# Decay factors of a recurrent layer kept in a PSUM bank for the scans, with the group norm's halves moved to other banks

## The chip, the cores and the metric

The kernel runs on the 8 cores of one Trainium2 chip. Every core works on 8 of the 64 samples, and no core talks to another. The metric is the device time of the slowest core in microseconds (us), as the median of several executions of the whole program.

## What is computed

Four layers follow one another on x (64 samples x 64 tokens x 256 channels): layer 0 is a cross-attention with 8 heads over channels, layer 1 a recurrent mixer with 32 heads of 8 channels, layer 2 a transformer block, layer 3 a small cross-attention. The change is in layer 1 alone. Cut to what it touches, with k, v, r, g and w projections of the same input:

```python
w = time_decay + jnp.tanh(xw @ decay_w1) @ decay_w2
w = jnp.exp(-jnp.exp(w)).reshape(B, L, H, S)          # the decay factors
def step(s, inp):
    k_l, v_l, w_l, r_l = inp
    a = k_l[..., :, None] * v_l[..., None, :]
    out = jnp.einsum('bhs,bhst->bht', r_l, faaaa * a + s)
    s_new = a + w_l[..., None] * s                    # the recurrence over tokens
    return (s_new, out)
_, outs = jax.lax.scan(step, s0, seq)
gm = jnp.mean(y, axis=-1, keepdims=True)
gv = jnp.mean((y - gm) ** 2, axis=-1, keepdims=True)
y = ((y - gm) * jax.lax.rsqrt(gv + EPS)).reshape(B, L, C) * gn_w + gn_b
x = x + y * g @ Wo.T
```

## The kernel before

A core's 8 samples are two groups of 4 (group 0 and group 1). A group's activations are 128 partitions (channels) x 256 columns (4 samples x 64 tokens), twice, for 256 channels; everything is fp32. The order of each engine's work is written out by hand: every engine has streams (generators that yield after each step), and a string in `TURNS` says which stream takes the next step. `M` and `N` are layers 1 to 3 of group 0 and of group 1, the small letters are steps of layer 0. Layer 0 of group 1 runs interleaved with layer 1 of group 0, and layer 1 of group 1 with the end of layer 1 and the attention of group 0. Each engine takes its instructions strictly in that order; waits are on semaphores that count steps.

PSUM has 8 banks of 128 x 512 fp32. Group g has four of them, `R[g][0]` to `R[g][3]`. Layer 0 has a bank `ptp` for its transposed probabilities, which in group 1 is the only one for them.

Layer 1 of a group, with the lines of the kernel before:

- TensorE (PE) projects k, the decay's logits, v, r and g (L691) into `R[g][0]`, `R[g][3]`, `R[g][1]`, `R[g][2]`, `R[g][3]`; ScalarE (ACT) copies them out (L1126; g by a Tanh, L1204, semaphore `eg`). The decay takes two exponentials: L1189 writes `e1 = exp(logit)`, and L1194, twice 128 x 252, writes `wsh = exp(-e1)` one token later, so that `wsh` at token l is the factor of token l-1. Its first token is zero, which GpSimd (POOL) wrote at the start (L1335): the scan then starts anew in each sample.
- VectorE (DVE) forms r*faaaa*k (L1643), PE sums it by heads into `R[g][0]` (L816), DVE multiplies this with v into `ybon` (L1655, semaphore `bonus`) and finishes the gate (L1658).
- Eight rounds k = 0 to 7, each over 2 of 16 state rows: PE spreads v over the channels into `R[g][1 + k % 2]` (L830), DVE multiplies by k into `av` (L1668), DVE runs two scans over 4 x 64 columns, state = wsh * state + av, in place in `av` (L1679), POOL multiplies the pair by r (L1385). DVE's order is outer(0), outer(1), scans(0), outer(2), scans(1), and so on. PE gathers four rounds at a time into `R[g][3]` (L844), and DVE adds `ybon` (L1686).
- Group norm: PE centres the two halves into `R[g][0]` and `R[g][2]` (L852), ACT squares them (L1207, L1210), PE takes the means into `R[g][1]` (L869), ACT takes the root (L1214), DVE scales (L1700, L1704) and multiplies (L1711, L1715), PE projects with Wo (L707).

Layer 0 of group 1, which is around the change: PE writes scores (L583), DVE takes their maximum (L1512), ACT exponentiates with row sums (L1112), DVE inverts the sums (L1519), POOL scales the probabilities (L1352), PE transposes them into `ptp` (L602), ACT or DVE copies them out (L1126 as `pt`, L1526), PE multiplies them with v (L618). The next L602 waits for the copy before it, as there is one `ptp`:

```python
pe.wait_ge(*at(g, "l0_P", 8 * n + h + 1))
...
else:
    pe.wait_ge(*turned(g, n, h - 1))
```

Of the kernel before, what the change touches and what calls it, by code (L numbers as in the profile page):

```python
# [34 lines left out]
ALU = mybir.AluOpType  # L35
# [3 lines left out]
P = 128  # L39
# [4 lines left out]
G = 4  # L44
# [32 lines left out]
for _name, _t, _n in (("l0_q", 4, 128), ("l0_k", 4, 64), ("l0_v", 4, 128), ("l0_o", 4, 64),  # L77
# [37 lines left out]
    dech_p=1, dech=1, decw_p=1, decw=1, rkv_p=4, rkv=3, eg=1, silu=1,  # L115
# [51 lines left out]
        "fqfeeeweeeqteeeeeetweeqtyeeeeetewyeeqeeteeeewteyeteqeeeteetyweetqteeteeteetwtyeetMMqMtteeMeettMeeytweeMMtqMMeeMtetetteetwyeetteett"  # L167
        "tyNNNMMNMNNNMNNMMNMMMMMNNMNMMMMMMNMNNMMNNNMMMMNNMMNNNNNNMNNMMNNMMNMMMMMNNNNNNMMNMNNNMNMNNMNNNNNNNMNMNMNN"
# [18 lines left out]
def program(nc, x, ctx, mask_self, mask_cross, cols_d, rows_d, wts_d, out):  # L187

    with ExitStack() as es:
# [29 lines left out]
        def on(g, name):  # L219

            return sem[name][g % len(sem[name])]

        def at(g, name, k):

            return on(g, name), max(0, k if name in OWN else g * PER[name] + k)
# [32 lines left out]
        def w(name, t=0):  # L258

            o, _, n = WTS[name]  # L260
            o += t * n
            return fold_w[:, o:o + n] if o < N_FOLD else wts[:, o - N_FOLD:o - N_FOLD + n]
# [30 lines left out]
        def per_group(name, *shape):  # L293

            return [sb(f"{name}{g}", *shape) for g in range(NG)]
# [18 lines left out]
        wsh = per_group("wsh", CT, G, L)  # L314
# [164 lines left out]
        def _(pe):  # L479
# [263 lines left out]
            def layer1(g):  # L743
# [104 lines left out]
                def group_mean(t):  # L848

                    pe.wait_ge(*at(g, "bonus", 1))  # L850
                    pe.wait_ge(*at(g, "wkv_y", t + 1))
                    mm(R[g][2 * t][:, 0:TOK], w("center8"), yc[g][:, t, :], start=True, stop=True).then_inc(on(g, "gn_p"), 1)  # L852
# [14 lines left out]
                for q in range(CT * PAIRS):  # L867
                    r = slice(2 * H2 * q, 2 * H2 * (q + 1))
                    last = mm(R[g][1][r, 0:P], w("mean8")[:, 0:2 * H2], gq[g][:].rearrange("p a b -> p (a b)")[:, q * P:(q + 1) * P], start=True, stop=True)  # L869
# [188 lines left out]
        def _(act):  # L1058
# [111 lines left out]
            def layer1(g):  # L1170
# [19 lines left out]
                last.then_inc(act_step, 1)  # L1190

                act.wait_ge(act_step, steps.next())
                for t in range(CT):
                    last = A(wsh[g][:, t, :, 1:L], e1[g][:, t, :].rearrange("p (b l) -> p b l", l=L)[:, :, 0:L - 1], ACT.Exp, scale=-1.0)  # L1194
# [10 lines left out]
                yield  # L1205
                act.wait_ge(*at(g, "gn_p", 1))
                A(gq[g][:, 0, :], R[g][0][:, 0:TOK], ACT.Square).then_inc(on(g, "gsq"), 1)  # L1207
# [6 lines left out]
                A(gq[g][:, 0, 0:P], R[g][1][:, 0:P], ACT.Sqrt, bias=eps[:], scale=1 / 16).then_inc(on(g, "grs"), 1)  # L1214
# [112 lines left out]
        def _(pool):  # L1327
# [5 lines left out]
            pool.memset(twos[:], 2.0)  # L1333
            for g in range(NG):
                pool.memset(wsh[g][:, :, :, 0:1], 0.0)  # L1335
                pool.memset(p3[g][:], 0.0)
                last = pool.memset(vbd[g][:], 0.0)
# [75 lines left out]
        def _(dve):  # L1413
# [212 lines left out]
            def layer1(g):  # L1626
# [43 lines left out]
                def scans(t, j):  # L1670

                    yield
                    dve.wait_ge(*at(g, "wkv_a", 4 * t + j + 1))

                    if t == 0 and j == 0:
                        dve.wait_ge(*at(g, "decw", 1))
                    for i in range(2):
                        s = av[g][:, t, 2 * j + i].rearrange("p b l -> p (b l)")
                        V.tensor_tensor_scan(s, wsh[g][:, t].rearrange("p b l -> p (b l)"), s, 0.0, ALU.mult, ALU.add).then_inc(on(g, "wkv_s"), 1)  # L1679
# [19 lines left out]
                for t in range(CT):  # L1699
                    last = V.tensor_scalar(yc[g][:, t, :], R[g][2 * t][:, 0:TOK], col("gn_w", t), None, ALU.mult)  # L1700
# [234 lines left out]
```

## Time and profile before

| | us |
|---|---|
| median of three executions | 382.82 (382.72 to 383.76) |
| the profiled execution: device time | 383.54 |
| the same: span of its slowest core (core 6) | 381.8 |
| the same: spans of the 8 cores | 376.4 to 381.8 |

The profiled execution lies 0.7 us above the median, and its device time 1.7 us above its span. The page shows for each engine its busy time, and the chain of waits: the work that ended last, followed back from the last instruction to whatever released each step. A timeline lists one engine's instructions in order of time, with its idle time and the releaser in brackets; x2 at the end of a row means two instructions that follow one another, and a duration of such a row is from the start of the first to the end of the last.

### The profile page before, as it was taken

Reading aid. Unit: us, or ns where it says so; the run is one execution under the profiler, and the core shown is the slowest. Engines: PE = TensorE matmul, PEld = TensorE weight load, DVE = VectorE, ACT = ScalarE, POOL = GpSimd, SP = SyncE. Lnnn points to the kernel's source line nnn. Section 1 sums busy time; section 2 is a strip of 40 time slices with the busy share of each in tenths; the row PEclk is TensorE's granted clock in tenths of the full one; section 3 lists DMA queues with packets and bytes.
Section 4 is the critical chain, followed back from the end, with each engine's and each line's share of the span. In section 5 each row is a group of like instructions: output and inputs, shape, how many; then the busy total and the mean of one; then the engine's idle time right before and its main releaser. Section 6 shows DMA issues by size and latency. Waiting matters only on the chain.

```text
span 381.8 us, 6658 instructions; the slowest of 8 cores (376.4 to 381.8 us)
## 1 busy us (share of the span) xinstructions
PE 332.6 (87%) x2472; PEld 231.2 (61%) x2472; DVE 246.4 (65%) x552; ACT 178.1 (47%) x504; POOL 134.2 (35%) x136
## 2 busy tenths in 40 slices
PE   0999999998869999999878989478988798999994
PEld 0865565554445566765535777256667676778872
DVE  2347687784733665488975669988559866762543
ACT  1155665756354855653424423055145723834532
POOL 3123646534424273464823304570007503300000
PEclk9999999999987999999996999869699999999998
DMA  7999630000000000000000000000000000000001
GB/s 162 349 316 322 121 79 3 0 3 3 27 0 2 1 2 0 2 1 3 0 2 0 0 2 1 2 0 2 0 2 2 1 4 0 2 2 0 0 2 55
DMA packets 8145, 14.03 MB, mean 37 GB/s; under 512 B 3505, under 2 KB 7217, under 8 KB 7474
## 3 DMA queue, kind: packets, MB, share of 16 engines
q1 hardware_dynamic: 8114, 13.61, 12.2%
q8 instruction: 20, 0.33, 0.3%
q14 instruction: 11, 0.09, 0.1%
HBM read 13.08 MB, written 0.52 MB: 36 GB/s over the span
## 4 chain that ended last, share of the span: by engine, by line
PE 62%; DVE 22%; ACT 7%; issue 4%; POOL 2%; DMA 2%; SPq 0%; DVEq 0%; ACTq 0%; POOLq 0%
PE bank L583 8%; PE bank L602 7%; PE bank L691 6%; PE bank L707 6%; PE bank L618 6%; DVE av L1679 6%; PE bank L982 4%; PE bank L1007 4%; DVE nm L1512 2%; PE bank L555 2%; PE bank L567 2%; PE bank L673 2%; PE bank L955 2%; DMA fold_w<-in_wts_dram 2%; PE bank L719 2%
## 5 line engine op out<-in xcount | busy, mean ns | idle before, releaser
L1352 POOL TENSOR_TENSOR p<-p,rs 128x512 f32<-128x512 f32 x64 | 66.2, 1053 | 81.8 <-DVE rs L1519 81.8
L1112 ACT ACTIVATE p<-bank,nm 128x256 f32<-128x256 f32 x128 | 59.2, 474 | 48.4 <-DVE nm L1512 45.8
L1512 DVE TENSOR_REDUCE nm<-bank 128x2 f32<-128x512 f32 x64 | 42.1, 682 | 28.7 <-PE bank L583 28.5
L602 PE MATMUL bank<-wts,p 128*128 128x128 f32 x256 | 41.1, 287 | 9.6 <-POOL p L1352 4.8
L602 PEld LDWEIGHTS bank<-wts,p 128*128 128x128 f32 x256 | 28.1, 143 | 30.4 <-POOL p L1352 15.0
L583 PE MATMUL bank<-c_d,q 64*128 64x256 f32 x256 | 38.7, 424 | 1.4 <-ACT p L1112 1.2
L618 PE MATMUL bank<-pt,v 128*64 128x256 f32 x256 | 35.1, 396 | 1.4 <-ACT pt L1126 0.8
L1369 POOL TENSOR_TENSOR rstd<-ve,nhalf 128x2 f32<-128x2 f32 x10 | 7.0, 702 | 76.4 <-DVE ve L1596 76.3
L583 PEld LDWEIGHTS bank<-c_d,q 64*128 64x128 f32 x256 | 24.3, 199 | 10.2 <-issue 7.8
L1679 DVE TENSOR_TENSOR_SCAN av<-wsh,av 128x256 f32<-128x256 f32 x32 | 29.9, 974 | 0.0
L1526 DVE COPY pt<-bank 128x512 f32<-128x512 f32 x32 | 21.6, 683 | 11.1 <-PE bank L602 9.2
L1385 POOL TENSOR_TENSOR av<-av,kvrg 128x512 f32<-128x512 f32 x16 | 21.1, 1321 | 17.7 <-DVE av L1679 17.7
L1112 ACT ACTIVATION_READ_ACCUMULATOR p<-bank,nm 128x1 f32 x128 | 26.1, 204 | 0.0
L1126 ACT ACTIVATE pt<-bank 128x512 f32<-128x512 f32 x32 | 19.3, 603 | 13.7 <-PE bank L602 13.6
L618 PEld LDWEIGHTS bank<-pt,v 128*64 128x64 f32 x256 | 16.7, 138 | 14.9 <-issue 9.1
L691 PE MATMUL bank<-mix,wts 128*128 128x256 f32 x80 | 19.6, 393 | 0.0
L1270 ACT ACTIVATE av<-av 128x512 f32<-128x512 f32 x16 | 9.7, 629 | 21.2 <-DVE av L1762 21.1
L707 PE MATMUL bank<-wts,mix 128*128 128x256 f32 x64 | 18.2, 423 | 0.0
L830 PE MATMUL bank<-kvrg,wts 128*128 128x256 f32 x64 | 16.2, 389 | 1.8 <-DVE av L1668 1.8
L691 PEld LDWEIGHTS bank<-mix,wts 128*128 128x128 f32 x80 | 15.2, 197 | 3.4 <-issue 1.4
L1379 POOL TENSOR_TENSOR mix<-mix,xs 128x512 f32<-128x512 f32 x10 | 11.7, 1181 | 13.6 <-DVE mix L1637 13.6
L707 PEld LDWEIGHTS bank<-wts,mix 128*128 128x128 f32 x64 | 12.6, 207 | 4.1 <-issue 1.6
(205 smaller groups left out, 618.6 us busy)
## 6 DMA issues: line engine op xcount, KB each, us to landing
wts<-in_wts_dram SPq DMA_DIRECT2D x4, 1872.0 KB, 20.7
x_d<-in_x_dram SPq DMA_DIRECT2D x4, 256.0 KB, 4.6
c_d<-in_ctx_dram SPq DMA_DIRECT2D x4, 256.0 KB, 6.1
wts<-in_wts_dram SPq DMA_DIRECT2D x1, 1024.0 KB, 11.6
fold_w<-in_wts_dram SPq DMA_DIRECT2D x2, 384.0 KB, 8.0
x_t<-in_x_dram SPq DMA_DIRECT2D x4, 128.0 KB, 5.7
sx<-in_ctx_dram SPq DMA_DIRECT2D x4, 128.0 KB, 13.6
out_dram<-xh SPq DMA_DIRECT2D x4, 128.0 KB, 1.7
```

The source lines that it names most:

```text
L583: last = mm(banks[e][:, t * C:(t + 1) * C], q0[r, n % 2, j, t * P:(t + 1) * P], c_d[g][r, n, :], start=True, stop=True)
L602: last = tr(turn_bank(g, h)[:, kt * C + qt * P:kt * C + (qt + 1) * P], p0[:, h % 4, qt, kt * P:(kt + 1) * P], ident)
L618: last = mm(yp[D0 * e:D0 * e + D0, 0:C], v0[:, n % 2, kt, (h + e) * D0:(h + e + 1) * D0], pt0[:, (h + e) % 4, kt, :], start=h == 0 and kt ...
L691: return mm(bank[:, o * TOK:(o + 1) * TOK], w(wname, t)[:, o * P:(o + 1) * P], src[:, t, :], start=t == 0, stop=t == CT - 1)
L707: last = mm(bank[:, at_p * C:(at_p + 1) * C], src[:, t, p * P:(p + 1) * P], w(wname, t), start=start and t == 0, stop=t == CT - 1)
L1112: last = A(p0[:, h % 4, qt, :], ring(g, bank)[:, qt * C:(qt + 1) * C], ACT.Exp, bias=nm0[:, h % 4, qt:qt + 1], accum_out=rs0[:, h, qt:qt + 1])
L1126: A(dst, src, ACT.Copy).then_inc(on(g, name), 1)
L1352: GT(p0[:, h % 4], p0[:, h % 4], rs0[:, h].unsqueeze(2).to_broadcast([P, 2, C]), ALU.mult).then_inc(on(g, "l0_P"), 1)
L1385: GT(a2, a2, rT[g][:, t:t + 1, :].to_broadcast([P, 2, TOK]), ALU.mult).then_inc(on(g, "wkv_p"), 1)
L1512: V.tensor_reduce(nm0[:, h % 4, :], two(ring(g, RING_USE[g]["scores", n, h // 2] + h % 2)[:]), AX, ALU.max, negate=True).then_inc(on(g, "l ...
L1526: V.tensor_copy(pt0[:, h % 4], two(turn_bank(g, h)[:])).then_inc(on(g, ("l0_pt_even", "l0_pt_odd")[h % 2]), 1)
L1679: V.tensor_tensor_scan(s, wsh[g][:, t].rearrange("p b l -> p (b l)"), s, 0.0, ALU.mult, ALU.add).then_inc(on(g, "wkv_s"), 1)
```

## The change

The factors exp(-e1) are no longer written to `wsh` in SBUF but into `R[g][0]`, and the scans read them there. `R[g][0]` holds the product of L816 until DVE has used it, so ACT writes the factors after `bonus`, as a step of its own behind the gate's Tanh; the zero of the first token is an ACT copy of a tile of zeros, 128 x 8. Semaphore `decw` is now raised twice: after e1, for PE's g projection into `R[g][3]`, and after the factors, for the first scan. The centred halves go to `R[g][1]` and `R[g][2]`, the means to `R[g][0]`. POOL clears one tile of zeros instead of `wsh`. The ACT string gets one more `M` and one more `N`.

```diff
-    dech_p=1, dech=1, decw_p=1, decw=1, rkv_p=4, rkv=3, eg=1, silu=1,
+    dech_p=1, dech=1, decw_p=1, decw=2, rkv_p=4, rkv=3, eg=1, silu=1,
...
-        wsh = per_group("wsh", CT, G, L)
+        none = sb("none", CT, G)
...
-                    mm(R[g][2 * t][:, 0:TOK], w("center8"), yc[g][:, t, :], start=True, stop=True).then_inc(on(g, "gn_p"), 1)
+                    mm(R[g][1 + t][:, 0:TOK], w("center8"), yc[g][:, t, :], start=True, stop=True).then_inc(on(g, "gn_p"), 1)
...
-                    last = mm(R[g][1][r, 0:P], w("mean8")[:, 0:2 * H2], gq[g][:].rearrange("p a b -> p (a b)")[:, q * P:(q + 1) * P], start=True, stop=True)
+                    last = mm(R[g][0][r, 0:P], w("mean8")[:, 0:2 * H2], gq[g][:].rearrange("p a b -> p (a b)")[:, q * P:(q + 1) * P], start=True, stop=True)
...
                     last = A(e1[g][:, t, :], R[g][3][:, t * TOK:(t + 1) * TOK], ACT.Exp, bias=col("time_decay", t))
-                last.then_inc(act_step, 1)
-
-                act.wait_ge(act_step, steps.next())
-                for t in range(CT):
-                    last = A(wsh[g][:, t, :, 1:L], e1[g][:, t, :].rearrange("p (b l) -> p b l", l=L)[:, :, 0:L - 1], ACT.Exp, scale=-1.0)
                 last.then_inc(on(g, "decw"), 1)
...
                 A(flat(sg[g]), R[g][3][:], ACT.Tanh, scale=0.5).then_inc(on(g, "eg"), 1)
                 yield
+
+                act.wait_ge(*at(g, "bonus", 1))
+                act.wait_ge(*at(g, "decw", 1))
+                decay = R[g][0][:].rearrange("p (t b l) -> p t b l", t=CT, l=L)
+                A(decay[:, :, :, 0], none[:], ACT.Copy)
+                for t in range(CT):
+                    last = A(decay[:, t, :, 1:L], e1[g][:, t, :].rearrange("p (b l) -> p b l", l=L)[:, :, 0:L - 1], ACT.Exp, scale=-1.0)
+                last.then_inc(on(g, "decw"), 1)
+                yield
...
-                A(gq[g][:, 0, :], R[g][0][:, 0:TOK], ACT.Square).then_inc(on(g, "gsq"), 1)
+                A(gq[g][:, 0, :], R[g][1][:, 0:TOK], ACT.Square).then_inc(on(g, "gsq"), 1)
...
-                A(gq[g][:, 0, 0:P], R[g][1][:, 0:P], ACT.Sqrt, bias=eps[:], scale=1 / 16).then_inc(on(g, "grs"), 1)
+                A(gq[g][:, 0, 0:P], R[g][0][:, 0:P], ACT.Sqrt, bias=eps[:], scale=1 / 16).then_inc(on(g, "grs"), 1)
...
+            pool.memset(none[:], 0.0)
             for g in range(NG):
-                pool.memset(wsh[g][:, :, :, 0:1], 0.0)
...
                     if t == 0 and j == 0:
-                        dve.wait_ge(*at(g, "decw", 1))
+                        dve.wait_ge(*at(g, "decw", 2))
                     for i in range(2):
                         s = av[g][:, t, 2 * j + i].rearrange("p b l -> p (b l)")
-                        V.tensor_tensor_scan(s, wsh[g][:, t].rearrange("p b l -> p (b l)"), s, 0.0, ALU.mult, ALU.add).then_inc(on(g, "wkv_s"), 1)
+                        V.tensor_tensor_scan(s, R[g][0][:, t * TOK:(t + 1) * TOK], s, 0.0, ALU.mult, ALU.add).then_inc(on(g, "wkv_s"), 1)
...
-                    last = V.tensor_scalar(yc[g][:, t, :], R[g][2 * t][:, 0:TOK], col("gn_w", t), None, ALU.mult)
+                    last = V.tensor_scalar(yc[g][:, t, :], R[g][1 + t][:, 0:TOK], col("gn_w", t), None, ALU.mult)
```

In the ACT string (group 0's part) the step stands at the third M of this piece:

```diff
-MMtqMMeeMtetetteetwyeetteett
+MMtqMMeeMMtetetteetwyeetteett
```

ACT's order, first place: group 0's layer 1 beside layer 0 of group 1. `e` is e1, `kvrg` the projections, `pt` the copied transposed probabilities, `p,rs` the exponentials with their row sums, `none` the zeros.

```order
 L1189 ACTIVATE e<-bank,cols 128x256 [waits decw_p]
 L1189 ACTIVATE e<-bank,cols 128x256
-L1194 ACTIVATE wsh<-e 128x4x63 [waits act_step]
-L1194 ACTIVATE wsh<-e 128x4x63
 L1126 ACTIVATE pt<-bank 128x512 [waits l0_AV,l0_T]
...
 L1112 ACTIVATE p,rs<-bank,nm 128x256 [waits l0_T,l0_nm]
 L1112 ACTIVATE p,rs<-bank,nm 128x256
-L1204 ACTIVATE kvrg<-bank 128x512 [waits rkv_p]
+L1199 ACTIVATE kvrg<-bank 128x512 [waits rkv_p]
+L1205 ACTIVATE bank<-none 128x8 [waits decw,bonus]
+L1207 ACTIVATE bank<-e 128x4x63 x2
 L1126 ACTIVATE pt<-bank 128x512 [waits l0_AV,l0_T]
```

The two exponentials stood ahead of a copy `pt` and of the v and r copies; they stand now behind the gate's Tanh and a wait for `bonus`, with a copy `pt` of layer 0 behind them.

ACT's order, second place: layer 1 of group 1 beside the feed-forward part of group 0 (`mix`, `e`).

```order
-L1218 ACTIVATE mix<-bank 128x512 [waits ffn_p]
-L1220 ACTIVATE mix<-mix 128x512 [waits frelu]
-L1223 ACTIVATE e<-bank 128x512 [waits ffn_p]
-L1204 ACTIVATE kvrg<-bank 128x512 [waits rkv_p]
+L1222 ACTIVATE mix<-bank 128x512 [waits ffn_p]
+L1224 ACTIVATE mix<-mix 128x512 [waits frelu]
+L1227 ACTIVATE e<-bank 128x512 [waits ffn_p]
+L1199 ACTIVATE kvrg<-bank 128x512 [waits rkv_p]
+L1205 ACTIVATE bank<-none 128x8 [waits decw,bonus]
+L1207 ACTIVATE bank<-e 128x4x63 x2
 L1121 ACTIVATE yy<-bank,cols 128x256 [waits ln_T0]
```

Here too the three instructions follow the Tanh; behind them stands the output of group 0's next norm.

PE's order around the first place is the same before and after; the L602 here is the transposition behind the product L816, and waits for an even copy out of `ptp`:

```order
L583 MATMUL bank<-c_d,q 128x256 [waits ring1,ring0,l0_qa]
L583 MATMUL bank<-c_d,q 128x256 x3
L816 MATMUL bank<-yy,wts 128x256 [waits ruk]
L816 MATMUL bank<-yy,wts 128x256
L602 MATMUL bank<-wts,p 128x128 [waits l0_pt_even,l0_P]
L602 MATMUL bank<-wts,p 128x128 x3
L830 MATMUL bank<-kvrg,wts 128x256 [waits rkv]
L830 MATMUL bank<-kvrg,wts 128x256
```

Nothing moved on PE; the copy that releases this L602 is the `pt` behind ACT's new step.

## Rows read from the trace of the kernel before

**Rows 1.** The page: busy times, chain of waits by engine and line.
```profile
PE 332.6 (87%) x2472; PEld 231.2 (61%) x2472; DVE 246.4 (65%) x552; ACT 178.1 (47%) x504; POOL 134.2 (35%) x136
PE 62%; DVE 22%; ACT 7%; issue 4%; POOL 2%; DMA 2%; SPq 0%; DVEq 0%; ACTq 0%; POOLq 0%
```
**Rows 2.** The scans' line: duration ns min/median/max, first and last start.
```profile
L1679 DVE TENSOR_TENSOR_SCAN av<-wsh,av x32: 657/682/1695, 165.1 to 247.7; 128x256 f32<-128x256 f32 x32
```
**Rows 3.** Timeline of DVE, rounds of group 1: start us, us, what.
```profile
229.78 1.26 DVE L1679 TENSOR_TENSOR_SCAN av<-wsh,av 128x256 f32<-128x256 f32 x2
...
231.53 1.99 DVE L1679 TENSOR_TENSOR_SCAN av<-wsh,av 128x256 f32<-128x256 f32 x2
...
235.92 0.65 DVE L1668 TENSOR_TENSOR av<-bank,kvrg 128x504 f32<-128x504 f32 x1
```
**Rows 4.** Timeline of POOL, the same rounds.
```profile
231.12 1.27 POOL L1385 TENSOR_TENSOR av<-av,kvrg 128x512 f32<-128x512 f32 x1 [2.30 <-DVE av L1679]
```
**Rows 5.** Lines L1668 and L1762 of DVE: duration ns min/median/max.
```profile
L1668 DVE TENSOR_TENSOR av<-bank,kvrg x16: 649/652/675, 163.9 to 243.4; 128x504 f32<-128x504 f32 x16
L1762 DVE TENSOR_TENSOR av<-av,mx x16: 691/708/1053, 251.7 to 331.5; 128x512 f32<-128x512 f32 x16
```
**Rows 6.** Timelines of POOL and DVE: around `bonus`, then `bonus` of group 1.
```profile
161.46 2.04 POOL L1352 TENSOR_TENSOR p<-p,rs 128x512 f32<-128x512 f32 x2 [5.70 <-DVE rs L1519]
162.21 0.68 DVE L1655 TENSOR_TENSOR yy<-bank,kvrg 128x512 f32<-128x512 f32 x1
...
224.03 0.69 DVE L1655 TENSOR_TENSOR yy<-bank,kvrg 128x512 f32<-128x512 f32 x1 [3.58 <-PE bank L816]
```
**Rows 7.** Timeline of ACT: e1, factors, Tanh, copy (group 0); group 1 behind Tanh.
```profile
151.52 0.85 ACT L1189 ACTIVATE e<-bank,cols 128x256 f32<-128x256 f32 x2
152.40 0.72 ACT L1194 ACTIVATE wsh<-e 128x252 f32<-128x252 f32 x2
...
159.14 0.61 ACT L1204 ACTIVATE kvrg<-bank 128x512 f32<-128x512 f32 x1
159.62 0.62 ACT L1126 ACTIVATE pt<-bank 128x512 f32<-128x512 f32 x1
...
230.39 1.02 ACT L1121 ACTIVATE yy<-bank,cols 128x256 f32<-128x256 f32 x2 [6.21 <-PE bank L673]
```
**Rows 8.** Chain of waits, 160 to 171 us: start us, us, what (issue: none waited for).
```profile
161.64 0.44 PE bank L602 x4
...
168.31 0.14 issue
```
**Rows 9.** Timelines of PE and DVE, end of layer 0's last sample.
```profile
186.64 0.66 PE L602 MATMUL bank<-wts,p 128*128 128x128 f32 x4 [0.23 <-POOL p L1352]
...
191.18 0.65 PE L628 MATMUL bank<-y,wts 128*64 128x256 f32 x2
...
192.52 0.45 DVE L1533 SCALAR_TENSOR_TENSOR xr<-bank,bo_all,x_t 128x256 f32<-128x256 f32 x1
```
**Rows 10.** Chain of waits, end of group 1's rounds.
```profile
246.22 2.17 DVE av L1679 x2
...
248.45 1.27 POOL av L1385
```
**Rows 11.** Timeline of PE, group 1's rounds and a later L727.
```profile
234.56 1.89 PE L830 MATMUL bank<-kvrg,wts 128*128 128x256 f32 x8
...
246.36 1.19 PE L852 MATMUL bank<-yy,wts 128*128 128x256 f32 x2 [5.12 <-DVE yy L1686]
247.49 3.68 PE L727 MATMUL bank<-wts,yy 128*64 128x128 f32 x32
...
295.03 1.97 PE L727 MATMUL bank<-wts,yy 128*64 128x128 f32 x32 [1.04 <-DVE av L1750]
```
**Rows 12.** Stretches of core 6: length, busy of PE, PEld, DVE, ACT, POOL, clock, DMA.
```profile
248.00:252.00 4.00, 4.00 (x42) 3.28 (x42) 3.13 (x6) 0.00 (x0) 3.55 (x3) 0.54 0.00 0
...
292.00:296.00 4.00, 2.76 (x58) 2.05 (x46) 3.97 (x6) 1.77 (x3) 1.45 (x2) 1.00 0.02 4
```

More of the change, by code:

```diff
@@ L166 @@
     scalar=(
-        "fqfeeeweeeqteeeeeetweeqtyeeeeetewyeeqeeteeeewteyeteqeeeteetyweetqteeteeteetwtyeetMMqMtteeMeettMeeytweeMMtqMMeeMtetetteetwyeetteett"
-        "tyNNNMMNMNNNMNNMMNMMMMMNNMNMMMMMMNMNNMMNNNMMMMNNMMNNNNNNMNNMMNNMMNMMMMMNNNNNNMMNMNNNMNMNNMNNNNNNNMNMNMNN"
+        "fqfeeeweeeqteeeeeetweeqtyeeeeetewyeeqeeteeeewteyeteqeeeteetyweetqteeteeteetwtyeetMMqMtteeMeettMeeytweeMMtqMMeeMMtetetteetwyeetteet"
+        "ttyNNNMMNMNNNMNNMMNNMMMMMNNMNMMMMMMNMNNMMNNNMMMMNNMMNNNNNNMNNMMNNMMNMMMMMNNNNNNMMNMNNNMNMNNMNNNNNNNMNMNMNN"
     ),
```

## The prediction

> **What bounds the kernel now.** I read the page first. PE is busy 87% of the span, DVE 65% and ACT 47%, and the chain of waits is 62% PE and 22% DVE [rows 1]. So the time is not one engine's sum, and an edit is worth what it does to the chain where it stands. The second view is the line of the scans: 32 of them, the fastest 657 ns, the median 682, the longest 1695 [rows 2]. The same work on the same shape takes up to 2.6 times as long, so something holds it. The timelines of DVE and POOL say what. A pair of scans in group 1 with POOL idle takes 1.26 us; the next pair takes 1.99 [rows 3]. POOL began its multiplication at 231.12 and ended it at 232.39 [rows 4]; the pair began at 231.53, and 1.99 less 1.26 is 0.73 us, about what POOL had left then (0.86). Scans and multiplication each read two operands in SBUF.
>
> Is it the two operands in SBUF? Two rows say yes. L1668, with one operand in PSUM and one in SBUF, keeps 649 to 675 ns over its 16 instructions, though several run while POOL works; L1762, with both in SBUF, goes up from 691 to 1053 [rows 5]. And L1655, a PSUM operand with an SBUF one, took 0.68 us inside a POOL stretch of 161.46 to 163.50 [rows 6]. A scan that takes its factors from PSUM should then run in about 0.66 us beside POOL.
>
> **The change part by part.**
>
> *Scans, group 1 (228 to 250 us).* Here DVE is the chain: pairs, products and pairs again without idle time, then POOL's last multiplication [rows 10]. Beside a busy POOL a pair costs the chain 1.91 us, against 1.18 without it (1.99 and 1.26 for the pair, less the 0.08 that the next instruction overlaps [rows 3]). Five pairs lose 0.73 us, one, which met POOL near its end, 0.1, and the last, with 2.17 [rows 10], 1.0: 3.6 + 0.1 + 1.0 = 4.7 us. Not all of it comes: product outer(4) on DVE needs the first half of PE's two spreads at 234.56 [rows 11], ready at about 235.6, as PE does group 0's projections before it. DVE began outer(4) at 235.92 [rows 3] and could begin it at 234.47 if pairs took 1.18, so it waits there for 1.2 us. The later spreads are early enough (each needs 1.1 us and DVE now gives 1.8 per round). **Gain 4.7 - 1.2 = 3.5 us.** What is late next: ACT, whose first step behind it waits for DVE, and the gather and centring on PE, which I find 0.1 us or more ahead of their users. So the gain is carried on.
>
> *Scans, group 0 (165 to 193 us).* Up to 181 us DVE waits for layer 0's PE and ACT between its rounds, so nothing there. In the last four pairs the excess over 1.26 us is 4.5 us in all, but the next instruction, L1533 at 192.52, needs PE's L628, which ended at 191.83 [rows 9]. L628 hangs on layer 0's last two transpositions, and of these the POOL wait of 0.23 us [rows 9] is all that scans delayed. L628 then ends at 191.60 and DVE goes on at 191.65: **gain 0.9 us.**
>
> *ACT's new place, group 0.* Here the change adds a wait. Behind the gate's Tanh (159.14, next instruction 159.62 [rows 7]) ACT waits for `bonus`, L1655 at 162.21 + 0.68 = 162.89 [rows 6]; this product hangs on DVE and PE work (L816, which ended at 161.64, where L602 began [rows 8]) that waits for nothing of ACT's, so it comes no later. Then the zeros and two exponentials. Queued behind them is layer 0's copy `pt` of 159.62, and PE's transposition L602 at 161.64 [rows 8], behind L816, waits for that copy since there is one `ptp`. PE takes its queue in order, so the spreads behind L602 wait too. Sum: 162.93 + 0.15 (zeros) + 0.64 (two exponentials, start to start) = 163.72; the copy takes 0.62, to 164.34 [rows 7]; from an ACT copy's end to PE's start 0.14 [rows 8]: 164.5 in place of 161.64 or, by the timeline's earlier start, 161.5. **Loss 2.9 us** on the chain. The pieces behind it up to 181 us follow one another on PE, ACT and DVE without a hole, so all of it is carried on.
>
> *The costs the trace does not show.* No ACT row writes PSUM: two exponentials from 0.64 us, as into SBUF, to 0.85, as L1189's pair with a PSUM operand [rows 7]; I take the first, whose shape and input are the same. Zeros: from next to nothing to 0.3 us, a 252-column exponential's step [rows 7]; I take the middle, 0.15. No scan reads PSUM: from 0.04 us less than now to the same, by L1668's 652 ns against L1762's 691 for 504 and 512 columns [rows 5]; I take the same. Together the ends are -0.6 us (16 scans on the chain) and +0.4 us.
>
> The Trainium skill, "VectorE: DVE Perf Modes", in its section on the TRN2 errata, speaks against the change: it gives a VectorE instruction 62 cycles more of fixed cost with a PSUM source than with an SBUF source, 65 ns at 0.96 GHz. By that rule 16 scans on the chain would lose 1.0 us, an estimate, and the sum would be a gain of 0.5 us; the rows of L1668 and L1762 show no such step.
>
> *Costing nothing.* The factors' old place (0.72 us on ACT at 152.40 [rows 7]) is followed by a copy that waited for PE anyway. PE's g projection waits for e1 instead of the factors and was not waiting. In group 1 `bonus` ends at 224.72 [rows 6], the factors are written by 225.7, ACT stood idle for 6.21 us to 230.39 [rows 7], and the first scan is at 229.78 [rows 3]: 4 us of cover; were it gone, the 0.8 us would count. The halves' new banks are free: `R[g][1]` was last read by outer(6), which stands before the scans that the centring waits for. POOL's clears lie in the first 3 us, beside the loads.
>
> **Sum:** -3.5 - 0.9 + 2.9 = **-1.5 us.** Against the profiled execution's 383.54 this is 382.0, and against the median 382.82, which lies 0.7 lower, **381.3 us**.
>
> **The rivals.**
>
> *The hole in PE makes its clock fall.* PE would stand from 161.5 to 164.4. After 5.12 us without work the trace shows the clock at 0.54, near 1.2 GHz, and L727 took 3.68 us there against 1.97 at full clock [rows 11, 12]: 1.7 us. That much on the chain gives 383.0. For it: cores differ in where they fall, and the slowest of eight decides. Against: 2.9 us is shorter than 5.12, and PE was full on both sides. Decides: a granted clock below 1 behind 164 us in the slowest core.
>
> *The scans are not relieved (the other side: slower).* If what holds a scan is the write to SBUF or the one SBUF read, the pairs stay at 1.9 us and only ACT's wait remains: 382.8 + 2.9 = 385.7. Against: L1668 also writes SBUF and reads one operand there, undisturbed [rows 5]. It decides where the pair beside POOL stays above 1.6 us: there the 4.4 us of gain fall below 2.9.
>
> *PSUM makes each scan longer*, by at most the 0.03 us between L1655 (0.68) and L1668 (0.65) [rows 5, 6], both with a PSUM operand: 16 on the chain, 0.5 us, 381.8. With the skill's figure of 65 ns it is 382.3, an estimate by "VectorE: DVE Perf Modes".
>
> *ACT's wait is absorbed*, or shorter holes in group 1 (PE stood 5.12 us, now about 3) keep the clock up: 382.8 - 4.4 = 378.4. For: PE stands still several times between 192 and 206 us. Against: the chain up to 192 has no hole in it.
>
> *The change does nothing:* L602 not delayed and scans bound by something else, 382.8. Little speaks for it.
>
> **How the numbers follow.** Chances: forecast 0.44, clock falls 0.18, scans not relieved 0.12, PSUM longer 0.08, wait absorbed or clock kept 0.15, nothing 0.03. A measurement of this kernel can tell about 0.3%, 1.15 us, from no change: faster is below 381.7, slower above 384.0. The forecast's own spread is 380.3 to 382.3 (its unknown costs, and where falls of the clock lie on the slowest core): 0.32 faster and 0.12 same. Absorbed: 0.15 faster. PSUM: 0.03 faster, 0.05 same. Clock: 0.11 same, 0.07 slower. Nothing: 0.03 same. Not relieved: 0.12 slower. Sum: faster 0.50, same 0.31, slower 0.19. The range reaches down almost to the absorbed case and up to the clock's, 379.0 to 384.3, and leaves out the unrelieved scans.
>
> **What the profile after would show.** Right: scans of at most about 700 ns with no long ones, pairs of 1.26 us; DVE with about 1.2 us idle in front of outer(4) of group 1; POOL's L1385 all at 1.27; ACT idle for about 3 us behind the Tanh of group 0, and PE idle 2.9 us in front of the L602 behind L816. Wrong: scans still above 1 us; no idle time on PE there; or a granted clock that falls at other places than before and sets the slowest core.

## The result, and the profile after

The kernel before took 383.77 us and the changed kernel 384.69 us (medians of 20 executions each), 0.9 us more. The ratio is 1.0031 with a 95% interval of 1.0015 to 1.0046: **slower by 0.3%**, where 381.3 us and a gain of 1.5 us had been forecast. In some executions (one of these 20, at 412.02 us) the cores of one or both dies run at a lower clock throughout; the ratios here and below leave such executions out. The median before had been 382.82 over three executions; over twenty it is 383.77, so the forecast gain would have meant about 382.3.

The page of the changed kernel, the same parts as [rows 1], with the span ahead:

```profile
span 382.2 us, 6661 instructions; the slowest of 8 cores (376.1 to 382.2 us)
PE 332.8 (87%) x2472; PEld 230.9 (60%) x2472; DVE 236.9 (62%) x552; ACT 178.5 (47%) x506; POOL 132.6 (35%) x135
PE 67%; DVE 17%; ACT 7%; issue 4%; POOL 2%; DMA 2%; SPq 0%; DVEq 0%; ACTq 0%; POOLq 0%
```

DVE lost 9.5 us of busy time, and its share of the chain fell from 22 to 17%. PE took that share over. The scans' line, answering to [rows 2], and POOL's multiplications:

```profile
L1683 DVE TENSOR_TENSOR_SCAN av<-bank,av x32: 660/674/686, 168.4 to 248.1; 128x256 f32<-128x256 f32 x32
L1389 POOL TENSOR_TENSOR av<-av,kvrg x16: 1263/1270/1278, 169.8 to 248.9; 128x512 f32<-128x512 f32 x16
```

No scan is held any more: the longest takes 686 ns, not 1695. POOL's multiplications are even too, 1263 to 1278 ns. DVE's timeline in group 1, answering to [rows 3], with the wait that the prediction placed in front of outer(4):

```profile
235.49 1.26 DVE L1683 TENSOR_TENSOR_SCAN av<-bank,av 128x256 f32<-128x256 f32 x2
...
237.24 1.27 DVE L1683 TENSOR_TENSOR_SCAN av<-bank,av 128x256 f32<-128x256 f32 x2
239.59 0.68 DVE L1672 TENSOR_TENSOR av<-bank,kvrg 128x504 f32<-128x504 f32 x1 [1.09 <-PE bank L830]
```

Now ACT and PE in group 0, answering to [rows 7] and [rows 8], from the timelines of core 7:

```profile
159.70 0.61 ACT L1199 ACTIVATE kvrg<-bank 128x512 f32<-128x512 f32 x1
163.47 0.18 ACT L1205 ACTIVATE bank<-none 128x8 f32<-128x8 f32 x1 [3.17 <-DVE yy L1659]
163.59 0.67 ACT L1207 ACTIVATE bank<-e 128x252 f32<-128x252 f32 x2
164.20 0.58 ACT L1126 ACTIVATE pt<-bank 128x512 f32<-128x512 f32 x1
```
```profile
161.06 1.13 PE L816 MATMUL bank<-yy,wts 128*128 128x256 f32 x4
164.92 0.63 PE L602 MATMUL bank<-wts,p 128*128 128x128 f32 x4 [2.73 <-ACT pt L1126]
165.38 1.89 PE L830 MATMUL bank<-kvrg,wts 128*128 128x256 f32 x8
```

ACT waits 3.17 us for `bonus`, and PE stands for 2.73 us in front of the transposition, then goes on. On core 2 of the same execution the same place reads:

```profile
164.99 1.08 PE L602 MATMUL bank<-wts,p 128*128 128x128 f32 x4 [2.73 <-ACT pt L1126]
165.87 3.62 PE L830 MATMUL bank<-kvrg,wts 128*128 128x256 f32 x8
169.29 1.06 PE L602 MATMUL bank<-wts,p 128*128 128x128 f32 x4
```

The eight matmuls of L830 take 3.62 us instead of 1.89: they run at half rate. Below, a *hole* is a stretch in which PE stands and waits, and a *fall* is a drop of the granted clock to the lower of its two levels. The stretches of that core show the fall (columns as in [rows 12], the granted clock third from the right):

```profile
160.00:164.00 4.00, 2.26 (x14) 1.37 (x12) 2.73 (x7) 0.83 (x4) 1.91 (x2) 1.00 0.00 0
164.00:168.00 4.00, 3.01 (x9) 2.57 (x10) 0.39 (x3) 3.27 (x12) 0.14 (x2) 0.51 0.00 0
168.00:172.00 4.00, 4.00 (x18) 2.80 (x17) 2.61 (x5) 0.60 (x1) 1.55 (x2) 0.63 0.01 2
```

A second place is behind layer 0's end. PE's and DVE's timelines of core 7, the DVE rows answering to [rows 9]; DVE, whose scans are now short, waits 2.50 us for L628 there:

```profile
195.46 1.07 PE L844 MATMUL bank<-av,wts 128*32 128x256 f32 x16
198.11 0.76 PE L673 MATMUL bank<-wts,xh 128*128 128x128 f32 x4 [1.58 <-DVE xh L1604]
```
```profile
191.31 1.26 DVE L1683 TENSOR_TENSOR_SCAN av<-bank,av 128x256 f32<-128x256 f32 x2
195.06 0.48 DVE L1537 SCALAR_TENSOR_TENSOR xr<-bank,bo_all,x_t 128x256 f32<-128x256 f32 x1 [2.50 <-PE bank L628]
```

and the stretches of core 7 there:

```profile
196.00:200.00 4.00, 1.95 (x18) 0.75 (x10) 2.32 (x11) 1.26 (x4) 0.71 (x1) 1.00 0.00 0
200.00:204.00 4.00, 3.33 (x14) 1.35 (x15) 2.09 (x6) 0.48 (x2) 0.00 (x0) 0.65 0.01 4
```

The same for core 6 of the kernel before, with the longest wait of PE between 196 and 203 us:

```profile
198.10 0.67 PE L756 MATMUL bank<-yy,wts 128*128 128x256 f32 x2 [1.14 <-DVE yy L1624]
200.00:204.00 4.00, 2.54 (x29) 1.60 (x27) 1.61 (x3) 3.42 (x5) 0.66 (x1) 0.99 0.00 0
204.00:208.00 4.00, 3.89 (x17) 2.31 (x16) 3.33 (x11) 0.53 (x2) 1.70 (x2) 0.50 0.00 0
```

Cut more finely, the clock fell there at 203.8 us, 11.3 us behind the last residual of layer 0, and in the changed kernel at 201.0 us, 5.9 us behind it.

**One table for everything below.** I cut each core's span at four instructions whose start times the lines' answers give: the gate's Tanh of group 0, the last residual of layer 0 (L1533 before), the Tanh of group 1, the first row maximum of attention (L1760 before). For core 6 before these are 159.1, 192.5, 223.6 and 251.0 of 381.8 us. The stretches from each to the next, and from the last to the end, are A, B, C and D. Values are from one profiled execution of each kernel, over its eight cores.

| kernel | A: rounds of group 0 | B: to group 1's Tanh | C: rounds of group 1 | D: the rest |
|---|---|---|---|---|
| before | 33.3 to 33.4, one 34.2 | 29.7 to 31.2 | 27.4 | 127.1 to 130.8 |
| changed | 35.4, one 38.2 | 29.7 to 32.4 | 23.9 | 127.7 to 130.8 |

A is 2.0 us longer and C is 3.5 us shorter, each to 0.1 us as the sum had it (+2.9 - 0.9, and -3.5). B, which no term spoke of, is up to 1.2 us longer on the slowest cores, and on one core A has 2.8 us more. What such a fall costs in all is less, as the rows of that core (2, A and B) and of core 7 (B) show:

```profile
159.80:198.00 38.20, 32.20 (x192) 20.76 (x189) 23.76 (x45) 15.81 (x50) 20.28 (x18) 0.91 0.00 1
198.00:227.70 29.70, 23.91 (x142) 16.92 (x142) 18.32 (x55) 11.41 (x22) 7.25 (x7) 1.00 0.00 1
```
```profile
195.10:227.50 32.40, 28.24 (x142) 19.07 (x141) 18.14 (x55) 11.35 (x21) 7.24 (x7) 0.84 0.00 1
```

Where the clock fell in A, it stayed at 1.00 through B. A and B together are 67.9 us on core 2, 67.8 on cores 6 and 7, and 66.0 to 67.1 on the others; before they were 63.5 to 64.6. The mean granted clock of the cores is 0.966 over the changed kernel's executions; in the kernel before, executed again beside the experiments, it is 0.971 to 0.972.

### The profile page after: what moved, and what is told of

Same layout as the page of the kernel before. It is cut to its first block, busy times and chain, and to the rows that moved or that the text cites. A ratio compares the mean times of both kernels' runs of the same rounds, so it can differ in the third digit from the quotient of the medians.

```text
span 382.2 us, 6661 instructions; the slowest of 8 cores (376.1 to 382.2 us)
## 1 busy us (share of the span) xinstructions
PE 332.8 (87%) x2472; PEld 230.9 (60%) x2472; DVE 236.9 (62%) x552; ACT 178.5 (47%) x506; POOL 132.6 (35%) x135
## 4 chain that ended last, share of the span: by engine, by line
PE 67%; DVE 17%; ACT 7%; issue 4%; POOL 2%; DMA 2%; SPq 0%; DVEq 0%; ACTq 0%; POOLq 0%
PE bank L602 8%; PE bank L583 8%; PE bank L691 7%; PE bank L618 7%; PE bank L707 6%; PE bank L982 4%; PE bank L1007 4%; PE bank L555 2%; PE bank L830 2%; PE bank L673 2%; PE bank L567 2%; DVE nm L1516 2%; DMA fold_w<-in_wts_dram 2%; PE bank L955 2%; PE bank L719 2%
## 5 line engine op out<-in xcount | busy, mean ns | idle before, releaser
L1356 POOL TENSOR_TENSOR p<-p,rs 128x512 f32<-128x512 f32 x64 | 65.3, 1039 | 84.9 <-DVE rs L1523 84.9
L602 PE MATMUL bank<-wts,p 128*128 128x128 f32 x256 | 41.1, 287 | 12.1 <-ACT pt L1126 4.3
L602 PEld LDWEIGHTS bank<-wts,p 128*128 128x128 f32 x256 | 28.0, 143 | 33.1 <-issue 16.6
L1389 POOL TENSOR_TENSOR av<-av,kvrg 128x512 f32<-128x512 f32 x16 | 20.3, 1270 | 12.3 <-DVE av L1683 12.3
L1683 DVE TENSOR_TENSOR_SCAN av<-bank,av 128x256 f32<-128x256 f32 x32 | 20.2, 673 | 0.0
L830 PE MATMUL bank<-kvrg,wts 128*128 128x256 f32 x64 | 16.0, 387 | 1.3 <-DVE av L1672 1.3
```

Of the source, the lines that this page charges most:

```text
L602: last = tr(turn_bank(g, h)[:, kt * C + qt * P:kt * C + (qt + 1) * P], p0[:, h % 4, qt, kt * P:(kt + 1) * P], ident)
L830: last = mm(bank[:, i * TOK:(i + 1) * TOK], w("spread", 2 * (k % 4) + i), vT[g][:, k // 4, :], start=True, stop=True)
L1356: GT(p0[:, h % 4], p0[:, h % 4], rs0[:, h].unsqueeze(2).to_broadcast([P, 2, C]), ALU.mult).then_inc(on(g, "l0_P"), 1)
L1389: GT(a2, a2, rT[g][:, t:t + 1, :].to_broadcast([P, 2, TOK]), ALU.mult).then_inc(on(g, "wkv_p"), 1)
L1683: V.tensor_tensor_scan(s, R[g][0][:, t * TOK:(t + 1) * TOK], s, 0.0, ALU.mult, ALU.add).then_inc(on(g, "wkv_s"), 1)
```

## The experiments

**The same order with the factors in SBUF.** Only the memory of the factors differs from the changed kernel:

```diff
-                decay = R[g][0][:].rearrange("p (t b l) -> p t b l", t=CT, l=L)
+                decay = wsh[g]
...
-                        V.tensor_tensor_scan(s, R[g][0][:, t * TOK:(t + 1) * TOK], s, 0.0, ALU.mult, ALU.add)
+                        V.tensor_tensor_scan(s, wsh[g][:, t].rearrange("p b l -> p (b l)"), s, 0.0, ALU.mult, ALU.add)
```

> The changed kernel with the factors written to SBUF and read from there by the scans, at the same place in ACT's order and behind the same wait for bonus; only the memory of the factors differs. Theory (relief comes from the scans having one SBUF operand less): scans go back to a mean of 0.97 us with long ones of 1.7, group 1's stretch from the gate's Tanh to the last scan is back at 24.1 us (20.6 with PSUM), group 0's is 36.3, and the time is about 4.4 us above the changed kernel, 387 to 390. Rival (the relief came from ACT's factors or from the order, not from the memory): the scans stay at 0.67 us and the time at the changed kernel's.

Measured: 1.0129 of the kernel before (1.0093 to 1.0166), 5.0 us slower. The scans' line:

```profile
L1684 DVE TENSOR_TENSOR_SCAN av<-wsh,av x32: 658/681/1697, 170.3 to 255.7; 128x256 f32<-128x256 f32 x32
```

A is 36.3 us, C 27.4. The relief is the memory's, not the order's, and ACT's wait alone costs A 2.9 us. On three of eight cores A is 39.1 to 39.2 instead of 36.3: the hole in PE, and behind it half the clock. All three have falls in B as well (a mean clock of 0.84 to 0.94, and B 30.6 to 32.5 us), so a fall in A does not always spare B.

**ACT's new step behind four more exponentials.** In ACT's string:

```diff
-MMtqMMeeMMtetetteetwyeetteet
+MMtqMMeeMteteMtteetwyeetteet
```

> The changed kernel with ACT's three new instructions of group 0 moved behind the next two copies and four exponentials of layer 0, so that PE's transposition behind L816 has its copy as early as in the kernel before. Theory (ACT's wait costs 2.9 us on the chain, and the clock's falls cost the rest of what is missing): PE's idle time in front of that L602 goes, the stretch from the gate's Tanh of group 0 to layer 0's last residual falls from 35.4 to 32.5 us (before the change 33.4), and the time is 2.9 us below the changed kernel and 2 to 4 us below the kernel before. Rival (the wait was cover that something else takes over, or the time is set by the clock alone): the stretch stays above 34 us, or it falls and the whole time moves by less than 1 us against the kernel before.

Measured: 0.9959 (0.9936 to 0.9983), 1.6 us faster than before and 2.8 below the changed kernel. A fell to 32.4, as the theory had it. But 4.4 us of work terms gave 1.6: the theory's 2 to 4 us was missed. B shows where: before it was 30.2 us on four cores and at most 31.2; now it is 31.1 or 31.2 on four cores, 32.2 to 33.1 on three and 30.6 on one. ACT's step begins at 163.25 us on core 1, no later than in the changed kernel (163.47 on core 7), where ACT had stood 3.17 us for it.

**The change in one group alone.** The other group keeps `wsh`, written behind e1; the edit for group 1 alone:

```diff
+                if g == 0:
+                    act.wait_ge(*at(g, "decw", 1))
+                    for t in range(CT):
+                        last = A(wsh[g][:, t, :, 1:L], e1[g][:, t, :].rearrange("p (b l) -> p b l", l=L)[:, :, 0:L - 1], ACT.Exp, scale=-1.0)
+                    last.then_inc(on(g, "decw"), 1)
...
-                act.wait_ge(*at(g, "bonus", 1))
+                if g == 1:
+                    act.wait_ge(*at(g, "bonus", 1))
```

Group 1 alone:

> The change in group 1 alone; group 0 keeps its factors in SBUF, written right behind e1 as before. Theory: group 0's stretch is 33.4 us as before, group 1's is 20.6 us, so 3.5 us less work on the chain; time 379 to 382, below the kernel before by 2 to 3.5 us, the rest being falls of the clock. Rival (a fall of the clock takes whatever is gained between 225 and 250 us): group 1's stretch is 20.6 us and the time stays within 1 us of the kernel before.

> The change in group 1 alone, once more, on other executions. If 0.9907 was right: 0.987 to 0.994 of the kernel before, and below late_factors.

Measured: 0.9907 (0.9883 to 0.9932), and the second time 0.9906 (0.9883 to 0.9930): 3.6 us faster than before. A is 33.4, C 23.9, and B 29.6 to 31.0 as in the kernel before. So group 1's part gives its 3.5 us whole, and the rival, that a fall of the clock takes it back, is out.

Group 0 alone:

> The change in group 0 alone; group 1's factors stay in SBUF. Theory (work on the chain adds up by parts, and the relief of group 0's scans merges two holes of PE around 195 us into one, after which the clock falls earlier): stretch to layer 0's last residual 35.4 us, group 1's stretch 24.1 us; the two work terms alone give +2.0 us, the clock some +1 to +2 us more, so 3 to 4.5 us slower than the kernel before. Rival (group 0's part costs only its own 2.0 us): 1.5 to 2.5 us slower, with the stretch between layer 0's last residual and group 1's Tanh at 30.2 to 31.2 us as before.

Measured: 1.0146 (1.0116 to 1.0176), 5.6 us slower; the work terms are 2.0, and I had expected 3 to 4.5. A is 35.4 on four cores and 38.2 to 38.3 on four. The latter have B at 29.6 or 29.7, so A and B together are 67.9 to 68.0 us there and 65.9 to 67.1 on the others. Against the slowest core before (64.5) that is 3.4 us; the other 2 us of the 5.6 are not located in these stretches. The stretches of one of the latter, core 6:

```profile
160.00:164.00 4.00, 2.71 (x18) 1.49 (x14) 2.29 (x7) 0.82 (x4) 1.47 (x2) 1.00 0.00 0
164.00:168.00 4.00, 2.56 (x8) 2.27 (x9) 0.55 (x1) 3.64 (x13) 0.57 (x1) 0.58 0.00 0
168.00:172.00 4.00, 4.00 (x17) 2.87 (x15) 2.64 (x5) 0.67 (x2) 1.13 (x2) 0.57 0.01 2
```

The hole stands at the same place in all cores; the fall behind it hits some of them. In these three kernels with the hole (changed, SBUF factors, group 0 alone) it was 1, 3 and 4 of eight. The time is that of the slowest core, so one such core is enough.

**Extra matmuls in the holes of the changed kernel.** If half the clock behind a hole is the missing cost, PE work that nobody reads, put into the hole, should give it back. The first try put 12, 7, 5 and 12 calls like these in four holes (the fourth, not shown, is in front of L852's centring in group 1):

```diff
+            def idle_work(bank, n):
+
+                for _ in range(n):
+                    mm(bank[:, 0:TOK], w("sum8"), w("Wk", 0), start=True, stop=True)
...
                 last.then_inc(on(g, "ruk_p"), 1)
+                if g == 0:
+                    pe.wait_ge(*at(g, "rkv", 3))
+                    idle_work(R[g][1], 12)
...
+                if g:
+                    idle_work(R[g][2], 7)
                 turn_norm(g, 1)
                 yield
+                if g:
+                    idle_work(R[g][2], 5)
```

> The changed kernel with extra matmuls, whose results nobody reads, in PE's holes: 12 in front of the transposition behind L816, 7 and 5 around group 1's first norm, 12 in front of the centring of group 1. They fit in the idle times (2.7, 1.6, 1.1 and 3.3 us), so at full clock they cost nothing. Theory (falls of the clock, moved and lengthened by the change's holes, took 2 to 3 us of the slowest core): no core shows low clock between 160 and 172 us, the low stretches between 195 and 225 us shrink below 7 us on every core, and the time falls by 1.5 to 3 us against the changed kernel. Rival (the clock has no part in it): the granted clock may rise, the time stays within 0.5 us or rises by what the matmuls cost.

Measured: 1.0038 (1.0020 to 1.0056), about the changed kernel's time. It decides nothing about the cost: A is 37.6 to 37.7, since each call is two matmuls in the trace, 0.46 to 0.48 us together, and 12 are twice the hole. The granted clock did rise: no core's A has a fall, and the mean over its executions is 0.983. The next kernels have 8 in the first hole and 5 and 3 behind layer 0; both holes, the first alone, the second pair alone:

> The changed kernel with 8, 5 and 3 extra matmuls in the same holes and in the one in front of the transposition behind L816 (2.7 us); fewer than in filled_holes, whose 12 did not fit (its first stretch grew by 2.2 us). Theory: the first stretch stays at 35.4 us, no core has low clock between 160 and 172 us, the time is 1 to 2.5 us below the changed kernel. Rival: first stretch longer than 35.6 us, or the time within 0.5 us of the changed kernel's or above.

> The changed kernel with extra matmuls (8) in the hole in front of the transposition behind L816 alone. Theory (two falls of the clock, each hitting some cores, and the slowest core decides): no core shows 38 us in the first stretch, but cores with 32.4 us between the residual and group 1's Tanh remain, so the time is 0 to 1 us below the changed kernel. Rival (the fall in the first hole alone sets the time): 2.5 us or more below the changed kernel.

> The changed kernel with extra matmuls (5 and 3) behind layer 0's end alone. Theory: the stretch from the residual to group 1's Tanh is at most 31.0 us, cores with 38.2 us in the first stretch remain in most executions, so the time is 0 to 2 us below the changed kernel and above after_fill. Rival (the fall behind layer 0 alone sets the time): as fast as after_fill.

| extra matmuls | ratio to before (95%) | A | B | D |
|---|---|---|---|---|
| none (changed kernel) | 1.0031 (1.0015 to 1.0046) | 35.4, one 38.2 | 29.7 to 32.4 | 127.7 to 130.8 |
| first hole | 1.0028 (1.0009 to 1.0048) | 35.8 to 35.9 | 31.2 to 33.1 | 127.5 to 130.8 |
| behind layer 0 | 1.0009 (0.9974 to 1.0044) | 35.3 to 35.4, five 38.2 to 38.3 | 30.1 to 31.1 | 127.8 to 130.9 |
| both | 0.9943 (0.9923 to 0.9963) | 35.8 to 35.9 | 30.6 to 31.0 | 127.7 to 128.2 |

Eight calls still overran by 0.5 us (row of core 4, where the hole is 2.7 us):

```profile
163.51 3.62 PE L746 MATMUL bank<-wts 128*128 128x256 f32 x16
```

So A missed its 35.4 us, and one sign of that run's rival (above 35.6) came true. Even so, both together are 3.4 us faster than the changed kernel (0.9943 against 1.0031 of 383.8), more than the 1 to 2.5 expected. Either alone gives almost nothing: cores that are spared one fall have the other, and the slowest decides. That interaction was what the theory said of the two single ones; their rivals, that one fall alone sets the time, are out. For the kernel with the pair behind layer 0 the interval is wide. In twelve of its thirteen executions the slowest core takes 380.9 us or more, and in one (379.64 us) no core takes more than 377.9; that one has no profile, so that no core fell in A there is only likely.

Where the 3.4 us lie is another matter. With both holes filled, A and B together are 66.4 to 66.9 us, 1.0 less than the 67.9 of the slowest cores without. D is at most 128.2 us instead of 130.8, 2.6 less. These rows are D of core 7 of the changed kernel and of core 4, the slowest, with both holes filled:

```profile
251.40:382.20 130.80, 115.35 (x1032) 89.02 (x1030) 83.67 (x195) 60.57 (x132) 25.95 (x21) 0.94 0.02 5
251.70:379.50 127.80, 111.46 (x1042) 86.56 (x1038) 83.57 (x195) 60.64 (x132) 25.51 (x21) 0.98 0.02 5
```

The kernel before has the long D too, on four of its cores. So most of what the extra matmuls give back is not shown to be a loss that the change caused.

**The same in the version with ACT's step behind, and in the kernel before.** late_factors with 5 and 3 calls behind layer 0; the kernel before with 1 and 3 in the same places:

> The kernel with the factors behind four exponentials (late_factors) and 5 and 3 extra matmuls that nobody reads in PE's two holes behind layer 0's end (1.57 and 1.14 us). Theory (late_factors gave 1.6 us where its work terms are 4.4, since the clock falls earlier behind the merged hole): the stretch from the last residual to group 1's Tanh falls from 31.1 to 33.1 to 30.2 to 31.2 us, the mean of the cores' low-clock time falls, and the time is 1 to 2.5 us below late_factors, 379.5 to 381. Rival (the missing gain lies elsewhere): that stretch may shrink, the time stays within 0.5 us of late_factors.

> The kernel before with 1 and 3 extra matmuls in the same two places behind layer 0's end, where its holes are 0.49 and 1.14 us. Theory (the change lengthened one of the two holes, and the extra matmuls only give back what falls of the clock take there): a smaller gain than late_fill over late_factors (3 us) has, 0 to 2.5 us below the kernel before, so that late_fill stays 3 us or more below it. Rival (late_fill's gain is the extra matmuls' own and not the change's): this kernel is 4 us or more below the kernel before.

Measured: 0.9864 (0.9840 to 0.9888) for the first, 378.88 us, **5.2 us below the kernel before**; 1.0003 (0.9986 to 1.0019) for the second. The gain over the version without them is 3.6 us, where 1 to 2.5 had been expected. B went from 30.6 to 33.1 down to 30.1 to 31.0, and no core has a long D.

In the kernel before, the extra matmuls shorten B as well, to 29.6 to 30.2 us, but the time does not follow: two cores have a fall in A (34.3 us) and the long D (130.8 and 130.9), and they decide. So the rival (4 us or more for the kernel before) is out as to the time. That all of the 3.6 us is the change's hole is not shown. Two views show the hole. PE of late_factors, core 1, with its stretch:

```profile
191.61 1.07 PE L844 MATMUL bank<-av,wts 128*32 128x256 f32 x16
194.25 0.76 PE L673 MATMUL bank<-wts,xh 128*128 128x128 f32 x4 [1.57 <-DVE xh L1604]
...
196.81 1.19 PE L756 MATMUL bank<-yy,wts 128*128 128x256 f32 x2 [1.14 <-DVE yy L1628]
```
```profile
196.00:200.00 4.00, 3.19 (x6) 1.19 (x6) 2.24 (x6) 0.62 (x3) 0.00 (x0) 0.59 0.02 4
```

PE of the kernel with group 1 alone, core 1, where group 0's scans are still held:

```profile
193.14 0.63 PE L845 MATMUL bank<-av,wts 128*32 128x256 f32 x6
194.79 1.05 PE L845 MATMUL bank<-av,wts 128*32 128x256 f32 x10 [1.02 <-POOL av L1397]
196.33 0.76 PE L674 MATMUL bank<-wts,xh 128*128 128x128 f32 x4 [0.49 <-DVE xh L1612]
```
```profile
196.00:200.00 4.00, 2.53 (x10) 1.13 (x10) 3.15 (x10) 1.57 (x4) 0.00 (x0) 1.00 0.02 4
```

Late scans kept half of the gather L845 back, and it lay between two short waits of 1.02 and 0.49 us. With the relief the gather runs at once, the waits join to one of 1.57 us, and the matmuls behind the next wait (L756, 1.19 us for two instead of 0.67) run at half the clock. That the joined wait is what brings the fall forward is my reading of the two views; filling it and the next one takes the early fall away.

**Fewer extra matmuls,** 3 and 2:

> late_fill with 3 and 2 extra matmuls in place of 5 and 3. In the traces each such matmul is two, 0.48 us together, so the 5 (2.4 us) overran the hole of 1.57 us and the stretch from the residual to group 1's Tanh was 30.7 to 31.0 us; 3 and 2 (1.4 and 1.0 us) fit. Theory (the extra matmuls gain by the clock, and cost by what overruns): that stretch is 30.1 to 30.3 us and the time 0 to 1 us below late_fill. Rival (fewer do not keep the clock up): some core shows 31.5 us or more there, and the time is 1 to 3 us above late_fill.

Inconclusive in time: the executions of this kernel take 393.91 to 399.77 us, those of the kernel before beside it 395.01 to 408.6, and there is no ratio. In its profile D is 144.9 to 150.5 us on four cores. On the other four B is 30.5 to 30.6 us, which misses the expected 30.1 to 30.3; with 5 and 3 it was 30.7 to 31.0 on seven cores and 30.1 on one. Two of the four cores with the long D have B at 31.7 and 31.8, the rival's sign, so whether fewer calls keep the clock up is open.

## Why the prediction was wrong

*Scans relieved by PSUM: right.* 660 to 686 ns, pairs of 1.26; factors in SBUF at the same place bring the long scans back. The figure of the Trainium skill, "VectorE: DVE Perf Modes", section on the TRN2 errata (62 cycles, 65 ns at its 0.96 GHz, more for a PSUM source), does not show here on an instruction with one operand in each memory: the mean is 673 ns, and the fastest scan was 657 with both in SBUF and 660 with one in PSUM.

*Group 1's gain of 3.5 us: right* (C 27.4 to 23.9, and 3.6 us in the time of the kernel with group 1 alone). The wait for PE's spread was 1.09 us instead of 1.2.

*Group 0's work terms, +2.9 and -0.9: right* (A 33.4 to 35.4, 36.3 with the wait alone, 32.4 with the relief alone). ACT's factors took 0.67 us for the pair into PSUM, against 0.72 into SBUF, and the zeros 0.12.

*The sum: wrong.* The step that failed is that -3.5 - 0.9 + 2.9 has no term for the clock: it took it as unchanged, and left its fall to a rival, "the hole in PE makes its clock fall", with 0.18 and 1.7 us. "PE was full on both sides" was no reason against it. The 5.12 us hole that served as the row to measure by was longer, and the trace of the kernel before held nearer rows: on core 6 the clock fell at 203.8 us although no wait of PE from 196 us on was longer than 1.14, and on core 4 it fell at 189.0 us, inside A (34.2 us). In the changed kernel and the experiments that kept the hole unfilled the fall came on 1 to 5 of eight cores in each profile. It added 2.8 us to A: the clock stood below 1 for 6.9 us in which PE was on the chain, not only for one stretch like that of L727. As B is mostly shorter behind it, the two stretches together grow by 0.8 to 2.2 us against the other cores of the kernels with group 0 alone and with the pair behind layer 0 filled.

*A cost that no step named.* Group 0's 0.9 us was carried on as a gain. It moved the gather L844 forward and joined two waits of PE in front of group 1's first norm, and the clock fell earlier behind them; B rose to 31.1 to 33.1 us on seven cores of the kernel with ACT's step behind, and took the 0.9 us back. Under "absorbed" I had read the holes between 192 and 206 us as a place that could swallow delay. They are where the clock fell.

*A small one:* the ends of the unknown costs were added up to -0.6 us; with the zeros' 0.15 it is -0.8.

Balance against the kernel before: -3.5 and +2.0 of work is -1.5; the measured +0.9 leaves 2.4 us. On the slowest cores of the two profiles A and B together went from 64.5 to 67.8 or 67.9 us. That is 3.3 to 3.4, of which 2.0 is work, so the falls in A and B account for 1.3 to 1.4 us. The remaining 1.0 is not located: D is 130.8 us on the slowest core of both, and the time ahead of A differs by up to 3 us between the cores of either kernel. That filling both holes gives back more than 2.4 us is no proof that the falls there cost as much, as most of it comes out of D.

## What to carry to other kernels

Here, moving one operand of a DVE instruction from SBUF to PSUM freed it from POOL, where both had read two operands in SBUF; look for instructions of one shape whose durations differ by more than a factor of two. Before a producer is moved behind a wait, look who stands behind it in its queue, and let the consumer's need set its place: two copies and four exponentials further back in ACT's queue it began no later and cost A nothing. And on a kernel of several cores give a new hole in TensorE a term of its own: here one of 2.73 us cost its stretch 2.8 us more than its length on the cores where the clock fell, and the slowest core sets the time. Then add up the stretches behind it too, as a fall in one can spare the next.

## What was not expected of the hardware

Behind the same hole of 2.73 us the granted clock fell to about half for 6.9 us on some cores and stayed at 1.00 on others of the same execution. At the second place it stood at 0.59 behind one hole of 1.57 us, and at 1.00 behind 1.02 and 0.49 us with matmuls between them. In five of the six kernels in which a fall in A occurs the cores that have it show the clock at 1.00 through B. Why cores differ is open.

D, which the change does not touch, has two lengths, 127.1 to 128.9 and 129.8 to 131.0 us (leaving out eight cores where it is 144.3 to 150.5, four in the profile of the first try at filling and four in that of 3 and 2 calls). In the profiles of the kernel before and of those with unfilled holes, one to five cores have the long one; in both kernels with all of their new holes filled at their size (the kernel with ACT's step behind, and the changed kernel with 8, 5 and 3 calls) none has. In the kernel filled behind layer 0 alone, the five cores with a fall in A are the five with the long D; in that with group 0 alone all four with a fall have it, and one without. In the kernel with factors in SBUF it is two of three. So a fall near 165 us often goes with more low clock a hundred us later. The long D also comes without one, on three cores of the kernel before and three of the changed kernel. Why is open; it was not tried.
